# Three gather blocks in sixteen supertiles move from GpSimd to single-row transfers on SyncE and ScalarE

### Which function is being tuned?

```python
h = jnp.maximum(_layernorm(x), 0.0)
# layer 0
x_t = _mlp2(h, W1n, b1n, W2n, b2n);  e_t = _mlp2(edge_attr_32, W1e, b1e, W2e, b2e)
agg = segment_sum(x_t[src] * e_t * dp_scale, dst)
x = x + layernorm_affine(h + agg * res_w)
h = jnp.maximum(_layernorm(x), 0.0)
# layer 1
e = concat([h[dst], h[src] - h[dst]])
m = relu(e @ W1 + b1) @ W2 + b2
out = segment_max(m, dst)            # 0 where a node has no edge
x = x + out
```

### What was edited?

In every period of 16 supertiles, the eighth gather of supertiles 7, 11 and 15 is left out on GpSimd (the first period has only the one of 15). Its 128 rows come as 128 direct transfers of one row each, whose addresses are read from SBUF into registers: SyncE issues those for supertiles 7 and 15, ScalarE those for 11, in portions of 8 or 12 rows at the end of 14 of the 16 supertiles. These three supertiles have buffers of their own. The other loads and stores of the loop move from SyncE to ScalarE, and the two segment rows come in one transfer. The 300 node transfers of 125 rows get 128. The preparation of masks and index halves on VectorE moves from the middle of the first node stage to behind it, and waits for constants move later.

```diff
+    X_AT = (7, 11, 15)
+    ACT_X = 1
+    ACT_STEPS = {12: (0, 12), 13: (12, 8), 14: (20, 8), 15: (28, 12), 0: (40, 8), 1: (48, 8), 2: (56, 12), 3: (68, 8), 4: (76, 8),
+                 5: (84, 12), 6: (96, 8), 7: (104, 8), 8: (112, 8), 9: (120, 8)}
...
# SyncE
+            def fetch_rows(i, b, table, idx_landed, used, landed, more):
+                sp.wait_ge(idx_landed[b], i * 16 + (16 if b == 2 else 0))
+                if since(i, 1):
+                    sp.wait_ge(used, (i - 1) * U + X_AT[b] + 1)
+                for q in range(P // ROWS_PER_LOAD):
+                    _, vals = nc.values_load_multi_w_load_instructions(
+                        row_idx[b][0:1, q * ROWS_PER_LOAD:(q + 1) * ROWS_PER_LOAD], engines=[mybir.EngineType.SP],
...
+                    for r in range(ROWS_PER_LOAD):
+                        p = q * ROWS_PER_LOAD + r
+                        sp.dma_start(got_x[b][p:p + 1, (HT - 1) * D:HT * D], table[bass.ds(vals[r], 1), :]).then_inc(landed[b][p * 2 // P], 16)
...
# GpSimd
-                for j in range(J):
-                    for s in range(2):
-                        pool.indirect_dma_start(
+                for c in range(HT - 1 if by_rows(i, m) else HT):
+                    j, s = c // 2, c % 2
+                    pool.indirect_dma_start(
...
-                                        first_sb[0:NP, c * D:(c + 1) * D], None).then_inc(scattered, 16)
+                                        first_sb[:, c * D:(c + 1) * D], None).then_inc(scattered, 16)
...
# ScalarE, layer 0
-            def layer0(t, u, k, last=False):
+            def layer0(t, u, k, i, m, last=False):
                 if since(t, 1):
                     rows_copy(t - 1, u + k - 1, 1 - k, back_done, stored, rows_ready)
+                    rows_store(t - 1, 1 - k, scan_rows, stored, rows_ready)
+                    if not last:
+                        load_seg(t + 1, 1 - k, mask_done, seg_in)
+                act.dma_start(tile_rows(first_rows, t), zeros[:, :]).then_inc(zeroed, 16)
                 if not last:
                     edge_mlp(t + 1)
+                    if within(t + 3):
+                        load_attr(t + 3, 1 - k)
+                fetch_rows(t, i, m, node_table, row_idx_in, xT_done, rows_in)
...
# ScalarE, layer 1
                     rows_copy(t - 1, u + k - 1, 1 - k, back1_done, stored1, rows1_ready)
+                    rows_store(t - 1, 1 - k, scan_rows1, stored1, rows1_ready)
+                if within(t + 2):
+                    load_seg(t + 2, k, lim_done, seg1_in)
+                    load_held(t + 2, k)
...
                 act.activation(msg_sb[:, :], bank[5][:, :], ACT.Identity, bias=b2_sb[:, :]).then_inc(m_ready, 1)
-
+                fetch_rows(t, i, m, node_table1, row1_idx_in, bT_done, rows1_in)
...
# TensorE: two more waits in front of the transposes of supertiles 7, 11 and 15
+                if by_rows(i, m):
+                    for half in range(2):
+                        pe.wait_ge(landed_rows[X_AT.index(m)][half], rows_count(i, m))
```

More of the change, by code:

```diff
@@ L19 @@
 GB = 4
+U = 16
+ROWS_PER_LOAD = 32
 EPS = 1e-5
@@ L32, in build @@
 def build(nc, x, src_streams, dst, attr_streams, W1n, b1n, W2n, b2n, W1e, b1e, W2e, b2e,
-          res_w, dp_scale, gamma, beta, W1, b1, W2, b2, out):
+          res_w, dp_scale, gamma, beta, W1, b1, W2, b2, hw_src, out):
     N, D = x.shape
@@ L46, in build @@
     HT = 2 * J
+    FULL, TAIL = ST // U, ST % U
+    X_AT = (7, 11, 15)
+    ACT_X = 1
+    ACT_STEPS = {12: (0, 12), 13: (12, 8), 14: (20, 8), 15: (28, 12), 0: (40, 8), 1: (48, 8), 2: (56, 12), 3: (68, 8), 4: (76, 8),
+                 5: (84, 12), 6: (96, 8), 7: (104, 8), 8: (112, 8), 9: (120, 8)}
+    PLAIN_ODD = [m for m in range(1, U, 2) if m not in X_AT]
+    assert P % ROWS_PER_LOAD == 0 and TAIL <= X_AT[0] and FULL >= 3 and U == 16 and SE // HC < P - 1
     H_LAST = HC - HT * (ST - 1)
@@ L55, in build @@
     scan_rows1 = nc.dram_tensor("scan_rows1", (2 * SE, D), F32, kind="Internal").ap()
-    first_rows = nc.dram_tensor("first_rows", (2 * SE + N, D), F32, kind="Internal").ap()
-    same_row = nc.dram_tensor("same_row", (E,), BF16, kind="Internal").ap()
+    first_rows = nc.dram_tensor("first_rows", (2 * SE + P * NC, D), F32, kind="Internal").ap()
+    seg_rows = nc.dram_tensor("seg_rows", (2, SE), BF16, kind="Internal").ap()
     with ExitStack() as ctx:
@@ L77, in build @@
         h_sb = sb("h_sb", [NP, NC * D])
-        agg_sb = sb("agg_sb", [NP, NC * D])
+        agg_sb = sb("agg_sb", [P, NC * D])
         first_sb = sb("first_sb", [P, NC * D])
-        sq_sb = sb("sq_sb", [NP, CH * D])
+        sq_sb = sb("sq_sb", [P, CH * D])
         stat_sum = sb("stat_sum", [NP, CH])
@@ L87, in build @@
         prev_sb = sb("prev_sb", [P, 1], I32)
-        same_sb = sb("same_sb", [P, HC], BF16)
+        same_sb = sb("same_sb", [P, HC + HC % 2], BF16)
         hi_sb = sb("hi_sb", [P, HC], BF16)
@@ L92, in build @@
         iota_i = sb("iota_i", [P, P], I32)
-        node_id_i = sb("node_id_i", [NP, NC], I32)
+        node_id_i = sb("node_id_i", [P, NC], I32)
         hot_hi = sb("hot_hi", [P, HT, NP], BF16)
         hot_lo = sb("hot_lo", [P, HT, NC], BF16)
-        counts = sb("counts", [NP, NC])
-        plan = sb("plan", [NP, 10, NC])
+        counts = sb("counts", [P, NC])
+        plan = sb("plan", [P, 10, NC])
         ends_plan, starts_plan, in1_plan, any_plan, span_plan, coef_plan, low_plan, t0_plan, t1_plan, ones_plan = \
             [plan[:, i, :] for i in range(10)]
[L100 to L103, removed]
+        row_sum = sb("row_sum", [P, 1])
+        before_sb = sb("before_sb", [P, 1])
+        last_idx = sb("last_idx", [P, NC], I32)
+        first_idx = sb("first_idx", [P, NC], I32)
         seam_row = sb("seam_row", [NP, D])
@@ L109, in build @@
         ident = sb("ident", [P, P])
-        before = sb("before", [NP, NP])
+        before = sb("before", [P, P])
         sel01 = sb("sel01", [3, 2, D], BF16)
@@ L129, in build @@
         beta_row = sb("beta_row", [NP, D])
-        scales = sb("scales", [NP, 2])
+        scales = sb("scales", [P, 2])
         idx_sb = [sb(f"idx_sb{i}", [P, HT], I32) for i in range(2)]
         got_sb = [sb(f"got_sb{i}", [P, J * 2 * D]) for i in range(2)]
+        got_x = [sq_sb[:, 0:SC], same_sb[:, 0:2 * SC].bitcast(F32), sq_sb[:, SC:2 * SC]]
+        row_idx = [sb(f"row_idx{i}", [1, P], I32) for i in range(3)]
         attr_sb = [sb(f"attr_sb{i}", [2 * EA, SC]) for i in range(2)]
@@ L162, in build @@
         zeroed = sem("zeroed")
+        got_x_in, row_idx_in, rows_in = sems("got_x_in", 3), sems("row_idx_in", 3), [sems(f"rows_in{b}") for b in range(3)]
         hid_lin = sem("hid_lin")
@@ L176, in build @@
         seg1_in, held_rows_in, got1_in, stored1 = sems("seg1_in"), sems("held_rows_in"), sems("got1_in"), sems("stored1")
+        got1_x_in, row1_idx_in, rows1_in = sems("got1_x_in", 3), sems("row1_idx_in", 3), [sems(f"rows1_in{b}") for b in range(3)]
         m01_done, lim_done, aT_done, aT_ready, held_done = [sem(s) for s in ("m01_done", "lim_done", "aT_done", "aT_ready", "held_done")]
@@ L188, in supertiles, with by_rows, gathered_into, gather_landed @@
         def supertiles(eng, body):
[L190 to L195, removed]
+            for m in range(U):
+                body(m, m // 2, m % 2, 0, m)
+            with eng.Fori(1, FULL - 1) as i:
+                for m in range(U):
+                    body(i * U + m, i * (U // 2) + m // 2, m % 2, i, m)
+            for t in range(U * (FULL - 1), ST):
+                body(t, t // 2, t % 2, t // U, t % U, t == ST - 1)
+        def by_rows(i, m):
+            return m in X_AT and (m == X_AT[-1] or since(i, 1))
+        def gathered_into(k, m):
+            return got_x[X_AT.index(m)] if m in X_AT else got_sb[k]
+        def gather_landed(landed, landed_x, k, m):
+            return landed_x[X_AT.index(m)] if m in X_AT else landed[k]
+        def gather_count(u, k, i, m):
+            if m in X_AT[:-1]:
+                return i * ((HT - 1) * 16) + HT * 16
+            if m == X_AT[-1]:
+                return i * ((HT - 1) * 16) + (HT - 1) * 16
+            if k:
+                return i * (len(PLAIN_ODD) * HT * 16) + (PLAIN_ODD.index(m) + 1) * HT * 16
+            return u * (HT * 16) + HT * 16
+        def rows_count(i, m):
+            return i * (P // 2 * 16) + (P // 2 * 16 if m == X_AT[-1] else 0)
         def blocks(t, c0, n=CH):
@@ L200, in over_d @@
         def over_d(col, c0):
-            return col[:, c0:c0 + CH].unsqueeze(2).broadcast_to((NP, CH, D))
+            return col[0:NP, c0:c0 + CH].unsqueeze(2).broadcast_to((NP, CH, D))
         def over_c(row, n=CH):
@@ L260, in _ @@
             const(beta_row[:, :], beta.partition_broadcast(NP))
[L261 to L264, removed]
+            const(scales[:, 0:1], res_w.partition_broadcast(P))
+            const(scales[:, 1:2], dp_scale.partition_broadcast(P))
             for ch in range(NCH):
@@ L269, in _ @@
```

(190 more changed lines are left out.)

22 lines of the change are left out of this document (2 added, 20 removed).

### Where does the old version spend its time?

The page is one execution under the profiler, slowest core; times in us unless marked ns, Lnnn a source line. Parts: engine busy times, 40 slices in busy tenths (PEclk is TensorE's granted clock), DMA queues, the critical chain, the costliest instruction groups (busy, mean ns, idle before and its releaser), DMA issues.

```text
span 8489.7 us, 80134 instructions
## 1 busy us (share of the span) xinstructions
PE 5342.0 (63%) x15268; PEld 2661.0 (31%) x15268; DVE 3640.7 (43%) x4605; ACT 1767.8 (21%) x2866; POOL 6301.3 (74%) x6572
## 2 busy tenths in 40 slices
PE   6777777777777777777325555555555555555550
PEld 3333333333333333333212222222222222222220
DVE  5555555555555555555623333333333333333333
ACT  2111111111111111111102222222222222222220
POOL 2777777777777777777777777777777777777776
PEclk9655555555555555555555555555555555555555
DMA  2333333333333333333113333233333333333231
GB/s 74 92 92 93 91 91 93 93 91 91 93 93 91 91 93 92 92 91 92 41 43 78 80 79 78 78 80 79 78 78 80 80 78 78 79 80 79 78 78 43
DMA packets 480577, 695.77 MB, mean 82 GB/s; under 512 B 147672, under 2 KB 149364, under 8 KB 480304
## 3 DMA queue, kind: packets, MB, share of 16 engines
q1 hardware_dynamic: 265390, 480.09, 17.2%
q0 software_dynamic: 214592, 215.35, 14.1%
q10 hardware_dynamic: 578, 0.13, 0.0%
HBM read 373.59 MB, written 321.09 MB: 82 GB/s over the span
## 4 chain that ended last, share of the span: by engine, by line
POOL 51%; issue 22%; DMA 14%; PE 10%; DVE 2%; POOLq 1%; ACT 0%; ACTq 0%; DVEq 0%; SPq 0%
POOL got_sb L383 46%; DMA got_sb<-node_table,idx_sb 14%; PE psum L595 9%; POOL agg_sb L396 2%; POOL agg_sb L411 1%; POOL first_rows L404 1%; DVE idx_sb L817 1%; DVE msg_sb L838 1%; PE psum L575 0%; PE psum L591 0%; POOLq L192 0%; PE psum L564 0%; DMA b2n_row<-in_b2n 0%; POOLq L380 0%; POOLq L379 0%
## 5 line engine op out<-in xcount | busy, mean ns | idle before, releaser
L383 POOL DMA_INDIRECT got_sb<-node_table,idx_sb x6256 | 5910.3, 945 | 2051.0 <-issue 1763.1
L595 PE MATMUL psum<-ident,got_sb 128*128 128x128 f32 x3128 | 870.2, 433 | 2031.1 <-DMA got_sb<-node_table,idx_sb 2031.1
L595 PEld LDWEIGHTS psum<-ident,got_sb 128*128 128x128 f32 x3128 | 559.1, 217 | 2708.3 <-issue 1379.5
L620 PE MATMUL psum<-hid_sb,W2e_sb 128*128 128x512 f32 x782 | 811.0, 1141 | 603.4 <-DVE hid_sb L763 603.4
L951 DVE TENSOR_TENSOR_SCAN held_sb<-psum,held_sb,eT_sb 128x512 f32<-128x512 f32 x390 | 500.1, 1282 | 1014.4 <-ACT eT_sb L523 1014.4
L958 DVE TENSOR_TENSOR hid_sb<-held_sb,psum 128x512 f32<-128x512 f32 x391 | 268.6, 687 | 1310.9 <-PE psum L595 1310.9
L595 PE MATMUL psum<-ident,run_sb 128*128 128x128 f32 x3128 | 828.4, 420 | 2.1 <-DVE run_sb L970 2.1
L616 PE MATMUL psum<-attr_sb,W1e_sb 64*128 64x512 f32 x782 | 808.8, 1136 | 4.9 <-DMA attr_sb<-in_attr_streams 4.9
L718 PE MATMUL psum<-act_sb,W_sb 128*128 128x512 f32 x782 | 748.7, 1061 | 0.1
L468 ACT ACTIVATE rows_sb<-psum 128x512 f32<-128x512 f32 x782 | 460.0, 588 | 1270.7 <-PE psum L595 1270.7
L529 ACT ACTIVATE act_sb<-hid_sb 128x512 f32<-128x512 f32 x391 | 246.0, 629 | 2137.9 <-DVE hid_sb L958 2137.9
(11 more groups left out here) (125 smaller groups left out, 3973.7 us busy)
## 6 DMA issues: line engine op xcount, KB each, us to landing
scan_rows<-rows_sb SPq DMA_DIRECT2D x782, 256.0 KB, 2.1
got_sb<-node_table,idx_sb POOLq DMA_INDIRECT x6256, 2.5
first_rows<-zeros SPq DMA_DIRECT2D x391, 256.0 KB, 2.3
held_in<-first_rows SPq DMA_DIRECT2D x391, 256.0 KB, 2.7
attr_sb<-in_attr_streams SPq DMA_DIRECT2D x391, 128.0 KB, 2.7
seg_sb<-same_row SPq DMA_DIRECT2D x1564, 1.0 KB
node_table<-agg_sb SPq DMA_DIRECT2D x10, 560.0 KB
agg_sb<-scan_rows,last_idx POOLq DMA_INDIRECT x200, 2.9
```

The source lines that it names most:

```text
L383: pool.indirect_dma_start(got_sb[k][:, (2 * j + s) * D:(2 * j + s + 1) * D], None, table, bass.IndirectOffsetOnAxis(ap=idx_sb[k][:, s * J ...
L595: last = pe.transpose(bank[b][:, j * P:(j + 1) * P], rows(j), ident[:, :])
L620: pe.matmul(bank[1][:, :], W2e_sb[:, :], hid_sb[:, :], start=True, stop=True).then_inc(e_mm, 1)
```

### How long did it take before?

| what | value |
|---|---|
| measured time | 8481.28 us |
| profiled execution, its own time | 8491.73 us |
| its span | 8489.7 us |
| GpSimd busy | 6301.3 us (74%) |
| TensorE matmul busy | 5342.0 us (63%) |
| VectorE busy | 3640.7 us (43%) |
| ScalarE busy | 1767.8 us (21%) |
| chain that ended last | POOL 51%, issue 22%, DMA 14%, PE 10%, DVE 2% |
| mean granted TensorE clock | 0.538 |

### Did it help?

The edit cost 4.2% of the run time.

The changed kernel takes 8842.62 us (median of 4 runs, 8842.36 to 8845.13), against 8481.07 us for the kernel before in the same comparison: 1.0425 times as long, 95% interval 1.0407 to 1.0443. Its profiled execution took 8842.36 us, with a span of 8840.6 us.

The account below looks back on a forecast made before the run. GpSimd's gathers were taken to bound both supertile loops; 175 us from fewer gathers, 108 from padding and some 10 from moved preparation took 8481 to about 8190 us. With a little layer 0 loss: 8210 us, range 8150 to 8500.

Parts of the forecast that it names:

- ScalarE's sum in layer 0: ScalarE's supertile in layer 0: copy, three issues, activations, another issue and 8 rows, about 10 us against 9.75.
- nearly the full gain: Whole kernel: likeliest case, a little loss in layer 0, 8210 us; faster by over 0.2% had chance 0.77.
- the strongest way to a slower kernel: Layer 0: a row costs ScalarE 0.5 us, supertile 11.1 us, 430 us more, about 8620 us; slower by over 0.2%: 0.19.
- Price of a row: Issuing one single-row transfer: 0.37 us, estimated 0.4 us with its register load; 8 rows on average 3.2 us.
- The rest of the program: ScalarE in layer 0 without rows: some 3 us to hidden activation, 3.57 us to second activation's end, another issue 0.5 us.
- The margin: ScalarE in layer 0 called tight: about 10 us a supertile against 9.75.
- The mean: ScalarE's rows in layer 0: GpSimd runs over 6 us ahead, so uneven portions are absorbed, the mean is not.
- Leaving out 70 gathers a layer: GpSimd in both supertile loops: 140 gathers fewer in all at 1.25 us each, worth 175 us.
- SyncE kept up: SyncE in the supertile loops: its 256 rows need 102 of the 156 us a period has left, so they fit.
- padded from 125 to 128 rows: The 300 node transfers: if row count makes them dear, padding takes off 42 + 31 + 35 = 108 us.
- The earlier start: First node stage: moving the preparation behind it should give some 10 us more, an estimate.
- the prediction's sum: Whole kernel: fewer gathers, padded node transfers and later preparation together take off 293 us, giving about 8190 us.

### Why was the prediction wrong?

The prediction was 8210 us, faster than before, with a range of 8150 to 8500 us; the kernel took 8842.6 us, 4.25% longer than before.

**The main cause.** In layer 0 ScalarE's serial program became longer than GpSimd's gathers. ScalarE's program for one supertile (copy, transfers, two activations, then a portion of single rows) took 11.03 us with 8 rows and 13.15 us with 12, where GpSimd needs 10.0 us for 8 gathers; layer 0 went from 3923 to 4450 us. TensorE, which had waited 327.5 us for gathered rows there, now waited 7.6 us for them and 1801.8 us for the hidden layer that starts on ScalarE. Issuing the same rows between ScalarE's two activations, where it waits for the edge MLP's second product, and changing nothing else, gave 8245.6 us, 0.9725 of the kernel before; with the rows taken off ScalarE in layer 0 it was 8261.1 us; with ScalarE's rows kept and the loads and stores back on SyncE there (which then issued no rows), 8291.2 us. So neither the rows, nor the transfers, nor their traffic is the cause alone: the length of one serial program with both in it is.

**The step that failed: ScalarE's sum in layer 0.** The prediction put ScalarE's supertile at "about 10 us against 9.75" for GpSimd and counted on "nearly the full gain". It named the mechanism itself, as the strongest way to a slower kernel, and had nearly all the terms; it priced a row too low, and passed over what its own sum already said.

- *Price of a row.* Forecast: 0.4 us, with the load of its number into a register. Measured: one row every 0.39 us without that load (8 rows in 3.21 us). The load came on top, 0.99 us for a portion, and some 0.3 us more went into the short steps around it. A portion of 8 took 4.51 us, 0.56 us a row, and not 3.2 us. This is more than the 0.5 us a row at which the prediction itself saw the time end on the slow side, at 8620 us. In the Trainium skill, "DMA: Bandwidth & Descriptors", section "Latency and other measured facts", a `tensor_load` has a floor of about 600 ns; here none of 644 took less than 710 ns, and the median was 975 ns.
- *The rest of the program.* Forecast: about 7.1 us (3 + 3.57 + 0.5). Measured: 6.52 us from the copy to the last issue, since that last issue (0.51 us) ran beside the second activation. This term was a little high.
- *The margin.* The prediction's own terms add up to 3 + 3.57 + 0.5 + 3.2 = 10.3 us, already over 9.75. It called this "about 10" and treated it as a draw. The longer of the two sets the pace, and GpSimd's lead, which it put at over 6 us, is spent once. By its own terms the forecast should have taken off 391 x 0.5 = some 200 us, which would have left a kernel of about 8390 us, still faster than before. The real price of the rows, (10 x 4.51 + 4 x 6.63) / 16 = 4.5 us a supertile on the mean and not 3.2, is worth another 391 x 1.3 = some 500 us, and that made it slower (both are estimates; 6.63 us is the portion of 12 rows).
- *The mean.* The two supertiles of a period without rows took 8.7 and 8.9 us, with some 2 us of waiting for TensorE before the copy that followed, and so gave back less than the 6.52 us suggest. The turn of the loop, which the sum did not have, took some 2.5 us a period (below). ScalarE's request for row numbers, one a period, starts at 1915.4 and two periods later at 2283.2 us: 183.9 us a period, 11.5 us a supertile, where the 125 gathers of a period need 125 x 1.25 = 156 us.

**Point by point, the rest.** Leaving out 70 gathers a layer was worth what the prediction said where the loop stayed bound by GpSimd: layer 1 got 92 us shorter, against 70 x 1.25 = 87.5 us. In layer 1 no round through VectorE stands between ScalarE's activations, as the prediction said; with 8 rows its program took 7.9 us there (6505.18 to 6513.12), and it kept up. SyncE kept up in both layers: it waited 1912 us in all for buffers to come free. The stages with the node transfers, which were padded from 125 to 128 rows, got 42 + 24 = 66 us shorter, and not 108. The earlier start gave 19 us, and not 10. With the rows issued between the activations, the whole change gained 8480 - 8246 = 234 us; the prediction's sum was 293 us.

**What else could have done it.** The granted TensorE clock did not fall: it was 0.59 of full speed on the mean from 200 to 4500 us after, 0.51 from 200 to 4000 us before. Loading of instructions grew with the unrolled loops, from 0.07 to 6.17 MB in its queue, but the kernel with the rows between the activations moves the same 6.17 MB and is fast. A part of the loss is the turn of ScalarE's loop, once in 16 supertiles. Between the last portion of a period and the next copy 2.85 us passed at the turn below (2149.61 to 2152.46), against 0.10 us after other portions, and 2.71 to 3.03 us at each of 21 turns of layer 0. Nearly all of it is idle time right behind the branch (line 205):

```profile
2149.71 0.05 ACTq L205
2149.76 2.51 issue
2152.28 0.05 ACTq L205
```

That is 21 x 2.5 = some 53 of the 527 us. In the kernel before (a loop of two supertiles) the same idle time was 0.11 us, and with ScalarE's rows taken out of layer 0 it was 0.2 us; with the rows between the activations it was 2.8 us, and yet that kernel is fast. Without it a period would still take some 181 us against the 156 of the gathers, so the turn is a part of the loss and not its cause; why it takes so long stays open.

### What carries over to other kernels?

Work that is moved from a saturated engine to one that looks idle lengthens the receiver's serial program, which its busy time does not show. ScalarE was busy 21% before; with the moved transfers its program took 6.5 us a supertile, 2.9 us of it a wait in the middle, and 4.5 us for 8 rows at its end made 11.0 us against the 10.0 of the gathers. Put issue work that depends on nothing late into such a wait, and add up the program's length from start to start, with every register load, before trusting the share of busy time. Where the sum comes out near the pace of the loop, take it as a loss.

### What did the runs show of the hardware?

- A transfer of one row of 256 bytes whose address comes from a register held ScalarE's queue for 0.229 to 0.235 us (minimum and median of 5888), with one issued every 0.39 us; on SyncE it was 0.224 and 0.225 us (12032). Large transfers cost little more to issue: 0.39 us for the store of 256 KB.
- Fewer rows took longer. On GpSimd the median gather of 125 rows took 1.20 us; padded to 128 rows it took 1.10 us between the layers and 0.944 us at the end, as long as the 128-row gathers of the loop. The scatter went from 1.18 to 0.97 us.
- Part of this gain is missing where VectorE worked over long rows at the same time. From GpSimd's and VectorE's timeline near the end of the kernel:

```profile
8719.19 1.49 DVE L1096 SCALAR_TENSOR_TENSOR sq_sb<-agg_sb,sq_sb 125x1280 f32<-125x1280 f32 x1
8719.58 1.92 POOL L430 DMA_INDIRECT agg_sb<-scan_rows,last_idx  x1 [0.31 <-issue]
8720.72 1.49 DVE L1097 TENSOR_TENSOR sq_sb<-sq_sb,plan 125x1280 f32<-125x1280 f32 x1
...
8729.52 0.94 POOL L430 DMA_INDIRECT agg_sb<-scan_rows,last_idx  x1 [0.30 <-issue]
```

  Of the 300 padded transfers 95 took over a tenth longer than the shortest of their line, and every one of these overlaps a VectorE operation of 1280 elements a row; 42 others overlap one and are not slow. The time above the shortest adds up to 23 + 6 + 12 = 41 us in the three groups, about the 42 us by which padding fell short of its forecast. That the two belong together is read from this coincidence and was not tried by itself.
